# Fused attention and gated-graph loop: the value projection put ahead of the last candidate product

## The chip, the cores and the metric

The kernel runs on one core of a Trainium2 chip. The metric is the device time of one execution in microseconds (us); where several runs are shown it is their median. Everything below was read from one profiled execution of the kernel before the change, beside three timed runs of it.

## What is computed

The input is 64 graphs of 128 nodes with 256 features. Four residual layers follow one another, each on the normalised and rectified state:

```
h = relu(layernorm(x));  x = x + gat(h, adj)
h = relu(layernorm(x));  x = x + attention(h, adj)      # 8 heads of 32, masked by adj
h = relu(layernorm(x));  x = x + gated(h, adj)          # T = 3 steps
h = relu(layernorm(x));  x = x + (adj @ h) @ weight + bias
```

Attention: q, k and v are projections of h; softmax over scores q k / sqrt(32) with the mask; the mix with v; an output projection. One gated step, with in_mat = out_mat = adj:

```
a  = adj @ h
z  = sigmoid([a, a] @ w3.T + h @ u3.T + biases)
r  = sigmoid([a, a] @ w4.T + h @ u3.T + biases)
hv = tanh([a, a] @ w5.T + (r * h) @ u5.T + biases)
h  = (1 - z) * h + z * hv
```

## The kernel before, in words

The 64 graphs are worked on in 16 groups of 4, so that a tile holds 2 chunks of 128 features by 512 tokens. Every f32 operand of a product is kept as two f16 halves (high and low), and each product is three matmuls per chunk (`product`, line 61); so most tiles have a "high" copy, made on ScalarE, and a "low" remainder, made on VectorE or GpSimd.

The attention layer and the gated layer are fused into one software pipeline, `attention_and_gates`. The order of the work is written out by hand, one `body(now)` for each engine, and tied together by semaphores; nothing is scheduled. A body works on several groups at once: the gated layer starts group g, attention scores and mixes group g+2 (`now.now`), and the projections q, k, v are made for group g+3 (`now.front`), while layer norm runs for g+4 (`now.norm`). Bodies run for g = -4 to 17; those for g = 2 to 11 are the hardware loop of two bodies each.

In a body there are three slots, and each runs one gated step: step 1 of group g-1, step 0 of group g, step 2 of group g-1. On TensorE a slot is `neighbours` (a = adj @ h into `a_ps`), `gate_from_h`, `gates_from_a` (w4, then w3 once r has been read) and `candidate` (w5 from a, then u5 from r*h, into the same `a_ps`). Between these stand pieces of attention, `side(p)` for p = 0 to 8: at even p below 8 the scores of one graph (`score_graph`), at odd p `others(now, p // 2)`, which waits until the scores have been masked, mixes one graph, projects one graph's output, and makes the projection q (i = 1) or k (i = 2). Slot 0 also turns a finished group's state (`turn`), and VectorE adds it to x (`finish`, line 905), which the candidate of slot 0 waits for (`x_done`).

Names that are needed below, by engine, with lines:

- TensorE: `project_v` is 24 matmuls of 256 columns into `front_ps`, which lies in two of the four banks of `side_ps`; `score_graph` (L1381) of the next group waits for `v_lo`. `neighbours` waits for `new_ready`, that is, until ScalarE has read the candidate out of `a_ps`.
- ScalarE: `candidate` (tanh, L1148), `v_high` (L1188), `a_high` (L1153), `rows_high` (L1141; once for the attention norm, once for the gated one), `mixed_high` (L1210), `update` (tanh of z, L1176), `exponential` (L1194).
- VectorE: `a_low` (L878), `normalise` (L865, four pieces), `v_low` (L953), `rows_low` (L872), `renew` (L893 and L897, four pieces that give the new h), `mask` (L916), `reset` (L885), `finish` (L905), `others` (L935, L923, L927).
- GpSimd: `bias_x` (L1088), `prob_low` (L1074), `change` (L1041).
- SyncE issues the transposing DMAs (`turn_norm`, `turn_prob`, `turn_mixed`, `turn_state`), in a written order too.

Before the change TensorE makes the v projection at p = 8, after the candidate of slot 2, and it is read out in the next body: on ScalarE behind the tanh of the candidate, on VectorE behind `a_low` and the normalisation for the gated layer. Each engine works through its own list in order.

Of the kernel before, what the change touches and what calls it, by code (L numbers as in the profile page):

```python
# [575 lines left out]
def attention_and_gates(nc, sem, dram, k):  # L576

    with ExitStack() as ctx:
# [94 lines left out]
        masked = sem("att_masked")  # L673
# [168 lines left out]
        def _(dve):  # L842
# [94 lines left out]
            def others(now, i):  # L937
                if now.closing(i):
                    add_out(now.closing(i))
                if now.mixing(i):  # L940
                    normalise_mixed(now.mixing(i))
# [7 lines left out]
            def v_low(at):  # L949
                for c in range(CHUNKS):  # L950
                    dve.wait_ge(v_hi, at.index * CHUNKS + c + 1)
                    to = v[at.parity][:, :, 2 * c:2 * c + 2, :, 0:HEAD]
                    dve.tensor_tensor(to[:, LO], front_ps[:, c, :].rearrange("p (b h e) -> p b h e", b=2, h=HEADS), to[:, HI],  # L953
                                      ALU.subtract).then_inc(v_lo, 1)

            def renorm(now, b):
                if now.late:
                    dve.wait_ge(x_ready, now.late.index * GROUP + b + 1)
                    settle(dve, s)
                    stats(gru, now.late, b)  # L960

            def body(now):
                step, before = now.steps[0], now.before[0]
                if step:
                    a_low(step)
                if now.start:
                    dve.wait_ge(att.rows_lo, (now.norm.index if now.norm else GROUPS) * CHUNKS)
                    normalise(gru, now.start)
                if now.now:
                    v_low(now.now)  # L970
                if now.start:
                    rows_low(gru, now.start, streams[now.g.parity].rows)
                if before:
                    renew(before)
                if now.scored(0):
                    mask(now.scored(0), 0)
                    mask(now.scored(0), 1)
                if step:
                    reset(step)
                if now.ended:  # L980
                    finish(now.ended)
                others(now, 0)
                renorm(now, 0)
                if now.scored(1):
                    mask(now.scored(1), 0)

                step, before = now.steps[1], now.before[1]
                if step:
                    a_low(step)
                if now.scored(1):  # L990
                    mask(now.scored(1), 1)
                if before:
                    renew(before)
                others(now, 1)
                if now.front:
                    project_low(now.front, q_hi, q_lo, qT, k.bias_q)
                if step:
                    reset(step)
                renorm(now, 1)
                if now.scored(2):  # L1000
                    mask(now.scored(2), 0)
                    mask(now.scored(2), 1)
                others(now, 2)

                step, before = now.steps[2], now.before[2]
                if step:
                    a_low(step)
                if now.front:
                    project_low(now.front, k_hi, k_lo, kT, k.bias_k)
                if before:  # L1010
                    renew(before)
                renorm(now, 2)
                if now.scored(3):
                    mask(now.scored(3), 0)
                    mask(now.scored(3), 1)
                if now.norm:
                    for b in range(GROUP):
                        stats(att, now.norm, b)
                    moments(att, now.norm)
                if step:  # L1020
                    reset(step)
                others(now, 3)
                if now.norm:
                    if now.norm.from_group(4):
                        dve.wait_ge(gru.rows_lo, (now.norm.index - 3) * CHUNKS)
                    normalise(att, now.norm)
                renorm(now, 3)
                if now.late:
                    moments(gru, now.late)
                if now.norm:  # L1030
                    rows_low(att, now.norm, att_rows)
# [104 lines left out]
        def _(act):  # L1136
# [75 lines left out]
            def body(now):  # L1212
                step, before = now.steps[0], now.before[0]
                if before:
                    candidate(before)
                if now.now:
                    v_high(now.now)
                if step:
                    a_high(step)
                if now.scored_last():  # L1220
# [65 lines left out]
                    exponential(now.scored(3), 0)  # L1286
                if step:
                    update(step)
                if now.scored(3):
                    exponential(now.scored(3), 1)  # L1290
                if now.norm:
# [7 lines left out]
        def _(pe):  # L1299
# [116 lines left out]

            def others(now, i):
                if now.now:
                    pe.wait_ge(masked, (now.scored(min(i, 3)).n + 1) * 2)
                if i < 4 and now.mixing(i):  # L1420
                    mix_graph(now.mixing(i))
                if i < 4 and now.closing(i):
                    project_out(now.closing(i))
                f = now.front
                if f and i == 1:
                    pe.wait_ge(att_hT_in, (f.index + 1) * HT_DMAS)
                    if f.from_group(1):
                        pe.wait_ge(v_lo, f.index * CHUNKS)
                    project(f, "q", q_ready)
                if f and i == 2:  # L1430
                    pe.wait_ge(q_lo, (f.index + 1) * CHUNKS)
                    project(f, "k", k_ready)
                if f and i == 4:
                    pe.wait_ge(k_lo, (f.index + 1) * CHUNKS)
                    project_v(f)

            def body(now):
                for slot in range(3):
                    step = now.steps[slot]
                    ended = now.ended if slot == 0 else None  # L1440

                    def side(p):
                        if p % 2 == 0 and p < 8 and now.scored(p // 2):
                            score_graph(now, p // 2)
                        elif p % 2 == 1 or p == 8:
                            others(now, p // 2)
                    if step:
                        neighbours(step)
                        gate_from_h(step)
                    side(slot * 3)  # L1450
                    if step:
                        gates_from_a(step)
                    if ended:
                        turn(ended, now.vacated)
                    side(slot * 3 + 1)
                    if step:
                        candidate(step, ended)
                    side(slot * 3 + 2)
# [236 lines left out]
```

## Time and profile before

| | us |
|---|---|
| median of 3 runs | 1522.29 (1522.18 to 1522.39) |
| the profiled execution, its own time | 1527.14 |
| its span, first to last instruction | 1525.2 |
| TensorE busy | 1218.9 (80%) |
| VectorE busy | 1032.3 (68%) |
| ScalarE busy | 876.0 (57%) |
| GpSimd busy | 851.8 (56%) |

The profiled execution took 4.85 us more than the median, and 1.94 us of it lie outside its span. The busy shares are means over layers with different limits: the first layer runs to about 250 us of the trace, the fused loop to about 1330 us, the last layer after it. The mean granted clock of TensorE over the span is 0.927 of its full 2.4 GHz.

### The profile page before, as it was taken

To read this page: it belongs to the slowest core of one execution; us is meant where nothing else is said; L and a number is where in the kernel's file an instruction comes from. 1 tells how busy PE (TensorE), PEld (TensorE's weight loads), DVE (VectorE), ACT (ScalarE), POOL (GpSimd) and SP (SyncE) were. 2 spreads that over 40 slices of the span, in tenths; PEclk is the share of its full clock that TensorE was granted. 3 is DMA by queue.
4 is the path that set the end of the run, shared out by engine and by line. 5 is a ranking of instruction groups with operands and counts; after the bars stand their busy time and mean duration, and the time that the engine had idled before them with its cause. 6 is when DMAs were issued, how large, how long until landed. Compare 5 with 4: busy or idle time off the path is not lost. (4 is left out here: it accounts for less than half of the span.)

```text
span 1525.2 us, 30740 instructions
## 1 busy us (share of the span) xinstructions
PE 1218.9 (80%) x10406; PEld 719.1 (47%) x10406; DVE 1032.3 (68%) x2806; ACT 876.0 (57%) x1771; POOL 851.8 (56%) x779
## 2 busy tenths in 40 slices
PE   0676673455698989989898998989898999996576
PEld 0555561233354555445455444545554555543465
DVE  6788984456748676675867677586777565441797
ACT  1676762444575656657565665656665575442574
POOL 3366663144555656565656656565665666443585
PEclk9999996767899999999999999999999999998799
DMA  4420000244354334435343443533434353210023
GB/s 143 125 70 0 0 1 14 45 84 77 56 91 76 64 63 77 73 59 94 74 63 66 74 74 59 95 68 60 76 63 75 69 80 70 39 28 15 28 90 103
DMA packets 322419, 98.44 MB, mean 65 GB/s; under 512 B 301936, under 2 KB 322160, under 8 KB 322288
## 3 DMA queue, kind: packets, MB, share of 16 engines
q1 hardware_dynamic: 322288, 96.70, 33.1%
q8 instruction: 81, 1.33, 0.4%
q14 instruction: 50, 0.41, 0.1%
HBM read 12.79 MB, written 8.39 MB: 14 GB/s over the span
## 5 line engine op out<-in xcount | busy, mean ns | idle before, releaser
L61 PE MATMUL mid_gate_ps<-mid_aT,w_split 128*128 128x512 f16 x1152 | 281.2, 402 | 8.4 <-ACT mid_r L1163 8.4
L61 PEld LDWEIGHTS mid_gate_ps<-mid_aT,w_split 128*128 128x128 f16 x1152 | 114.5, 103 | 162.1 <-issue 30.8
L1052 POOL TENSOR_TENSOR mid_rh<-mid_r,mid_rh 128x512 f16<-128x512 f32 x96 | 109.7, 1163 | 136.1 <-ACT mid_rh L1169 136.1
L916 DVE CUSTOM_DVE_ANT_0 mid_score<-mid_side_ps,mask_bias 128x128 f32<-128x128 f32 x512 | 114.3, 286 | 79.7 <-PE mid_side_ps L1381 57.9
L1074 POOL TENSOR_TENSOR mid_prob<-mid_score,mid_prob 128x512 f16<-128x512 f32 x128 | 153.0, 1216 | 25.7 <-ACT mid_prob L1203 25.7
L1194 ACT ACTIVATE mid_score<-mid_score,mid_row_min 128x128 f32<-128x128 f32 x512 | 160.5, 391 | 11.7 <-DVE mid_row_min L916 11.6
L1041 POOL TENSOR_TENSOR mid_new<-mid_new,mid_h 128x512 f32<-128x512 f32 x96 | 122.6, 1289 | 58.4 <-ACT mid_new L1148 57.8
L1046 POOL TENSOR_TENSOR mid_hT<-mid_h,mid_hT 128x512 f16<-128x512 f32 x64 | 72.7, 1157 | 133.7 <-ACT mid_hT L1158 133.7
L878 DVE TENSOR_TENSOR mid_aT<-mid_a_ps,mid_aT 128x512 f16<-128x512 f32 x96 | 65.4, 692 | 111.9 <-ACT mid_aT L1153 111.9
L61 PE MATMUL mid_a_ps<-mid_rh,w_split 128*128 128x512 f16 x576 | 132.3, 379 | 4.3 <-POOL mid_rh L1052 4.3
L61 PE MATMUL mid_gate_ps<-mid_hT,w_split 128*128 128x512 f16 x576 | 134.7, 384 | 0.0
L61 PE MATMUL mid_a_ps<-mid_aT,w_split 128*128 128x512 f16 x576 | 132.3, 379 | 2.2 <-DVE x_res L905 2.2
L61 PE MATMUL mid_side_ps<-mid_att_hT,w_split 128*128 128x512 f16 x384 | 97.9, 409 | 23.4 <-DMA mid_att_hT<-mid_att_rows 19.8
L1080 POOL TENSOR_TENSOR mid_mixed_split<-mid_mixed,mid_mixed_split 128x256 f16<-128x256 f32 x64 | 60.1, 939 | 99.2 <-ACT mid_mixed_split L1210 99.2
L1163 ACT ACTIVATE mid_r<-mid_gate_ps,bias_r 128x512 f32<-128x512 f32 x96 | 64.1, 685 | 81.3 <-PE mid_gate_ps L61 81.2
L1381 PE MATMUL mid_side_ps<-mid_kT,mid_qT 32*128 32x128 f16 x1536 | 38.0, 238 | 86.7 <-DVE mid_v L953 43.2
L1148 ACT ACTIVATE mid_new<-mid_a_ps,bias_h 128x512 f32<-128x512 f32 x96 | 64.4, 683 | 73.9 <-PE mid_a_ps L61 73.9
L935 DVE TENSOR_TENSOR x_res<-x_res,mid_side_ps 128x256 f32 (+1 forms) x64 | 26.8, 418 | 108.6 <-PE mid_side_ps L61 108.6
L885 DVE SCALAR_TENSOR_TENSOR mid_r<-mid_r,mid_h 128x512 f32<-128x512 f32 x96 | 75.8, 820 | 27.8 <-ACT mid_r L1163 27.7
L61 PE MATMUL mid_a_ps<-adjT,mid_rows 128*128 128x128 f16 x1152 | 76.1, 223 | 20.9 <-DMA mid_rows<-mid_hT 12.7
L61 PEld LDWEIGHTS mid_a_ps<-mid_rh,w_split 128*128 128x128 f16 x576 | 55.3, 98 | 75.3 <-POOL mid_rh L1052 10.1
L61 PEld LDWEIGHTS mid_a_ps<-mid_aT,w_split 128*128 128x128 f16 x576 | 54.3, 98 | 63.3 <-DVE x_res L905 2.9
(145 smaller groups left out, 2720.4 us busy)
## 6 DMA issues: line engine op xcount, KB each, us to landing
x_res<-in_x SPq DMA_DIRECT2D x16, 512.0 KB, 3.8
out<-x_res SPq DMA_DIRECT2D x16, 512.0 KB, 2.9
raw_weights<-in_weights SPq DMA_DIRECT2D x1, 3328.0 KB, 15.3
mid_probT<-mid_prob SPq DMA_TRANSPOSE x64, 4.5
mid_mixedT<-mid_mixed_split SPq DMA_TRANSPOSE x64, 2.6
rows<-in_rows SPq DMA_DIRECT2D x1, 512.0 KB, 4.1
mid_rows<-mid_hT SPq DMA_TRANSPOSE x32, 5.2
raw_weights<-in_weights SPq DMA_DIRECT2D x1, 256.0 KB, 2.8
```

The costliest lines, as they stand in the source:

```text
L61: last = pe.matmul(out, stationary(a, c), moving(b, c), start=start and c == 0 and n == 0, stop=stop and c == chunks - 1 and n == len(PART ...
L878: dve.tensor_tensor(aT[:, LO, c, :], a_ps[:, c, :], aT[:, HI, c, :], ALU.subtract).then_inc(a_lo, 1)
L885: dve.scalar_tensor_tensor(r[:, c, :], r[:, c, :], 1.0, step.st.h[:, c, :], ALU.add, ALU.mult).then_inc(rh_full, 1)
L916: last = dve.tensor_tensor_reduce(score[x.parity][:, 4 * h + i, :], side_ps[:, i, nodes(h)], k.mask_bias[:, 0, :], -scale, FAR, ALU.add, A ...
L1041: pool.tensor_tensor(new[:, c, :], new[:, c, :], step.st.h[:, c, :], ALU.subtract).then_inc(change_ready, 1)
L1046: pool.tensor_tensor(step.st.hT[:, LO, c, :], step.st.h[:, c, :], step.st.hT[:, HI, c, :], ALU.subtract).then_inc(h_lo, 1)
L1052: pool.tensor_tensor(rh[:, LO, c, :], r[:, c, :], rh[:, HI, c, :], ALU.subtract).then_inc(rh_lo, 1)
L1074: pool.tensor_tensor(prob[x.parity][:, LO, heads(h), :], score[x.parity][:, heads(h), :], prob[x.parity][:, HI, heads(h), :], ALU.subtract ...
L1080: pool.tensor_tensor(mixed_split[j][:, LO, :], mixed[j][:].rearrange("p h e -> p (h e)"), mixed_split[j][:, HI, :], ALU.subtract).then_inc ...
L1148: act.activation(new[:, c, :], a_ps[:, c, :], ACT.Tanh, bias=k.bias_h[:, c:c + 1]).then_inc(new_ready, 1)
L1163: act.activation(r[:, c, :], gate_ps[:, c, :], ACT.Tanh, scale=0.5, bias=k.bias_r[:, c:c + 1]).then_inc(r_ready, 1)
L1194: last = act.activation(score[x.parity][:, i, :], score[x.parity][:, i, :], ACT.Exp, scale=-1.0, bias=row_min[:, x.parity, i:i + 1])
```

## The change

The v projection moves from p = 8 to p = 7, in `others(now, 3)`: it now stands behind the gates of slot 2 and ahead of that slot's candidate. Its two readers move from the next body into the same one: `v_high` on ScalarE to the place after `update` of slot 2, between the two halves of the last exponential, and `v_low` on VectorE to the place after `others(now, 3)`, ahead of the normalisation for attention. Side p = 8 is now empty, so nothing stands between the candidate of slot 2 and the next body's neighbour sums. No instruction is added or dropped except bookkeeping of registers.

```diff
@@ VectorE, body
                 if now.start:
                     normalise(gru, now.start)
-                if now.now:
-                    v_low(now.now)
                 if now.start:
                     rows_low(gru, now.start, streams[now.g.parity].rows)
...
                 others(now, 3)
+                if now.front:
+                    v_low(now.front)
                 if now.norm:
...
@@ ScalarE, body
                 if before:
                     candidate(before)
-                if now.now:
-                    v_high(now.now)
                 if step:
                     a_high(step)
...
                 if step:
                     update(step)
+                if now.front:
+                    v_high(now.front)
                 if now.scored(3):
                     exponential(now.scored(3), 1)
@@ TensorE, others
-                if f and i == 4:
+                if f and i == 3:
                     pe.wait_ge(k_lo, (f.index + 1) * CHUNKS)
                     project_v(f)
@@ TensorE, side
-                        elif p % 2 == 1 or p == 8:
+                        elif p % 2 == 1:
                             others(now, p // 2)
```

On TensorE, at the end of the hardware loop (slot 2 of its second body), the difference is this; `mid_side_ps<-w_split,mid_att_hT` is the v projection, `mid_a_ps<-mid_aT` and `mid_a_ps<-mid_rh` the two halves of the candidate:

```order
 L61 MATMUL mid_side_ps<-mid_v,mid_probT 128x33 x24
 L61 MATMUL mid_side_ps<-w_split,mid_mixedT 128x256 x6
-L61 MATMUL mid_a_ps<-mid_aT,w_split 128x512 x12
-L61 MATMUL mid_a_ps<-mid_rh,w_split 128x512 x12
-L61 MATMUL mid_side_ps<-w_split,mid_att_hT 128x256 x24
+L61 MATMUL mid_side_ps<-w_split,mid_att_hT 128x256 x24
+L61 MATMUL mid_a_ps<-mid_aT,w_split 128x512 x12
+L61 MATMUL mid_a_ps<-mid_rh,w_split 128x512 x12
 L761 REGISTER_ALU
 L761 COMPARE_AND_BRANCH
```

The 24 matmuls of v have moved up past the 24 of the candidate, and the loop's branch now follows the candidate.

On VectorE, at the boundary between two bodies, this is the order of the changed kernel from `others(now, 3)` on:

```order
L927 TENSOR_TENSOR mid_mixed<-mid_side_ps,mid_inv_sum 128x256
L953 TENSOR_TENSOR mid_v<-mid_side_ps,mid_v 128x16x32 x2
L862 REGISTER_ALU
L865 TENSOR_SCALAR mid_normed<-x_res,mid_att_moments,mid_att_rstd 128x256 x4
L851 BN_STATS mid_gru_stats<-x_res 128x6
L859 BN_AGGR mid_gru_moments<-mid_gru_stats 128x2 x4
```

Before, the two instructions of L953 were not there but some ten rows later, behind `a_low` and the normalisation for the gated layer.

On ScalarE this is the order of the changed kernel at the same boundary:

```order
L1176 ACTIVATE mid_z<-mid_gate_ps,bias_z 128x512 x2
L1188 CAST mid_v<-mid_side_ps 128x16x32 x2
L1194 ACTIVATE mid_score<-mid_score,mid_row_min 128x128 x4
L1141 ACTIVATE mid_att_rows<-mid_normed 128x512 x2
L761 UNCONDITIONAL_BRANCH
L761 ISA
L1148 ACTIVATE mid_new<-mid_a_ps,bias_h 128x512
```

L1188 has moved from behind the tanh of the candidate (L1148) to ahead of it, and ahead of `rows_high` (L1141), which keeps its place in front of that tanh.

## Rows read from the trace of the kernel before

**Rows 1.** Waits of TensorE: who waited for whom; total us, times, longest.

```profile
PE mid_side_ps L1381 <- DVE mid_v L953: 43.2, 11, 5.3
...
PE mid_side_ps L1381 <- issue: 29.5, 5, 9.9
...
PE mid_side_ps L61 <- DMA mid_att_hT<-mid_att_rows: 19.8, 1, 19.8
```

**Rows 2.** Timeline, TensorE: start, duration, operation, idle before and its releaser.

```profile
490.85 2.75 PE L61 MATMUL mid_a_ps<-mid_aT,w_split 128*128 128x512 f16 x12
...
530.85 2.75 PE L61 MATMUL mid_a_ps<-mid_aT,w_split 128*128 128x512 f16 x12
533.99 2.76 PE L61 MATMUL mid_a_ps<-mid_rh,w_split 128*128 128x512 f16 x12 [0.39 <-POOL mid_rh L1052]
536.59 2.78 PE L61 MATMUL mid_side_ps<-w_split,mid_att_hT 128*128 128x256 f16 x24
539.21 1.50 PE L61 MATMUL mid_a_ps<-adjT,mid_rows 128*128 128x128 f16 x24
540.55 2.75 PE L61 MATMUL mid_gate_ps<-mid_hT,w_split 128*128 128x512 f16 x12
547.64 0.83 PE L1381 MATMUL mid_side_ps<-mid_kT,mid_qT 32*128 32x128 f16 x24 [4.33 <-DVE mid_v L953]
548.40 7.67 PE L61 MATMUL mid_gate_ps<-mid_aT,w_split 128*128 128x512 f16 x24
...
558.04 2.75 PE L61 MATMUL mid_a_ps<-mid_aT,w_split 128*128 128x512 f16 x12
...
1162.09 2.75 PE L61 MATMUL mid_a_ps<-mid_aT,w_split 128*128 128x512 f16 x12
```

**Rows 3.** Timeline, VectorE, around the same boundary.

```profile
532.21 4.43 DVE L865 TENSOR_SCALAR mid_normed<-x_res,mid_att_moments,mid_att_rstd 128x256 f32 x4
...
540.70 1.36 DVE L878 TENSOR_TENSOR mid_aT<-mid_a_ps,mid_aT 128x512 f16<-128x512 f32 x2 [0.93 <-ACT mid_aT L1153]
541.98 3.99 DVE L865 TENSOR_SCALAR mid_normed<-x_res,mid_gru_moments,mid_gru_rstd 128x256 f32 x4
545.89 1.28 DVE L953 TENSOR_TENSOR mid_v<-mid_side_ps,mid_v 128x512 f16<-128x512 f32 x2
547.09 1.75 DVE L872 SCALAR_TENSOR_TENSOR mid_rows<-mid_normed,mid_rows 128x512 f16<-128x512 f32 x2
...
549.97 1.28 DVE L897 SCALAR_TENSOR_TENSOR mid_h<-mid_new,mid_h 128x512 f32<-128x512 f32 x2
...
552.86 0.68 DVE L885 SCALAR_TENSOR_TENSOR mid_r<-mid_r,mid_h 128x512 f32<-128x512 f32 x1
...
556.67 1.28 DVE L905 TENSOR_TENSOR x_res<-x_res,mid_a_ps 128x512 f32 x2 [1.73 <-PE mid_a_ps L1359]
```

**Rows 4.** Timeline, ScalarE, around the same boundary.

```profile
533.65 1.27 ACT L1194 ACTIVATE mid_score<-mid_score,mid_row_min 128x128 f32<-128x128 f32 x4
536.67 1.15 ACT L1141 ACTIVATE mid_att_rows<-mid_normed 128x512 f16<-128x512 f32 x2 [1.75 <-DVE mid_normed L865]
...
538.87 1.13 ACT L1188 CAST mid_v<-mid_side_ps 128x512 f16<-128x512 f32 x2
...
547.12 0.39 ACT L1210 CAST mid_mixed_split<-mid_mixed 128x256 f16<-128x256 f32 x1
```

**Rows 5.** Timeline, GpSimd, around the same boundary.

```profile
533.90 2.59 POOL L1088 TENSOR_TENSOR x_res<-x_res,attn_bias 128x512 f32 x2
536.45 2.78 POOL L1074 TENSOR_TENSOR mid_prob<-mid_score,mid_prob 128x512 f16<-128x512 f32 x2
```

**Rows 6.** Timeline, VectorE, first body of the pipeline.

```profile
275.90 1.38 DVE L865 TENSOR_SCALAR mid_normed<-x_res,mid_att_moments,mid_att_rstd 128x256 f32<-128x256 f32 x4 [1.52 <-POOL mid_att_rstd L1069]
```

**Rows 7.** Timeline, TensorE, two other idle times.

```profile
876.27 1.74 PE L61 MATMUL mid_a_ps<-adjT,mid_rows 128*128 128x128 f16 x24 [2.29 <-issue]
...
1217.13 0.52 PE L1381 MATMUL mid_side_ps<-mid_kT,mid_qT 32*128 32x128 f16 x24 [3.14 <-issue]
```

More of the change, by code:

```diff
@@ L1418, in others @@
                 if now.now:
-                    pe.wait_ge(masked, (now.scored(min(i, 3)).n + 1) * 2)
-                if i < 4 and now.mixing(i):
+                    pe.wait_ge(masked, (now.scored(i).n + 1) * 2)
+                if now.mixing(i):
                     mix_graph(now.mixing(i))
-                if i < 4 and now.closing(i):
+                if now.closing(i):
                     project_out(now.closing(i))
```

## Prediction

> **What bounds the kernel now.** I read the waits of TensorE first. One wait belongs to this change: the scores of a new group wait for VectorE's low half of v, 43.2 us in 11 times, and 29.5 us more in 5 times at the same line where the profile names no releaser [rows 1]. There are 16 groups and 11 + 5 waits: every group pays once. TensorE's timeline around one boundary between bodies shows what goes with it [rows 2]: candidate, v projection, neighbours and the h part of the gates run without a gap, then TensorE idles 4.33 us, and after it 24 gate matmuls take 7.67 us, where 12 take 2.60 from one start to the next at the full clock (533.99 to 536.59). So 2.5 us more go to a clock at its lower level, 1.2 instead of 2.4 GHz. The boundary I measure is from the w5 half of slot 2's candidate to the w5 half of the next slot 0: 530.85 to 558.04, 27.19 us. From 490.85 to 1162.09 the slot 0 candidates are 10 bodies apart, 67.12 us each, and from 490.85 to 530.85 is 40.00, so the mean boundary is 27.12.
>
> Then I read the engines that feed this wait. VectorE [rows 3] is full from 532.21 on but for a short wait before `a_low`: normalisation for attention, `a_low`, normalisation for the gated layer to 545.97, `v_low` to 547.17, which frees the scores. It goes on without a gap: rows, renewed state, mask to 552.86, `reset`. Only then does TensorE, with its slow gates, hold it up: `finish` waits 1.73 for the turned state and ends at 557.95; the candidate starts at 558.04. So **two chains end within 2 us of each other** at 558.04: TensorE's own, with the stall, and VectorE's. The reader should see that the second is hardly shorter than the first.
>
> **The change, part by part**, in the times of that same boundary.
>
> *TensorE, slot 2.* v runs from 530.85 for 2.62 (536.59 to 539.21), w5 to 536.07. The 0.39 that u5 waited for r*h [rows 2] is covered by v. u5 ends at 538.67; what followed v before now may start 0.54 earlier.
>
> *ScalarE.* `v_high` costs 1.13 in either place. The new place is open at 533.65, when the tanh of z is done and half of v has been there for some 1.5 us; it ends at 534.8, and the last exponential at 536.0. ScalarE idled 1.75 there before [rows 4], so this costs nothing as long as `rows_high` is not ready earlier.
>
> *VectorE, where the price lies.* `v_low` waits for `v_high`: VectorE is free at 532.21 and idles until 534.3, then takes 1.28, to 535.6. The normalisation starts 3.4 us later than before. It took 4.43 beside GpSimd's `bias_x` and `prob_low` [rows 3, 5], and 1.38 with GpSimd idle [rows 6]. Each piece waits out a GpSimd instruction of 1.15 to 1.4. From 535.6, `bias_x` is nearly done and two pieces of `prob_low` remain; I let one piece of four wait for each of these three and run the last freely: 4.3, to 539.9.
>
> *The wait that replaces the old one.* `rows_high` stands in front of the candidate's tanh on ScalarE, and the tanh must read `a_ps` before TensorE may write the neighbour sums there. Both took 538.87 - 536.67 = 2.20 [rows 4]. From 539.95 the first half of the tanh is done at about 541.6. TensorE, ready at 538.67, **waits 2.9 us before the neighbours**. The v projection used to cover this. Then neighbours 1.34 (to 542.95), gates from h 2.6, scores with no wait 0.45: the gates from a start at 546.1 instead of 548.40.
>
> *VectorE again.* `a_high` and `a_low` follow the neighbours: `a_low` ends at 544.5, before 542.06. The normalisation for the gated layer then meets `change` and `prob_low` as before; I take the 3.99 it took: to 548.5, before 545.97. Now the gain: `v_low` is gone from here. `rows_low` waits 0.6 for ScalarE's half and ends at 550.4, before 548.84. Renewing takes 2.4 and masking 1.7 [rows 3] (549.97 to 551.17, twice, and on to 552.86): 554.6. `reset` 1.3, `finish` 1.28 with the turned state already there: 557.2. The candidate of slot 0 starts at 557.3.
>
> *TensorE in the meantime* has room: w4 ends at 548.7, w3 must wait for r, whose tanh stands behind `rows_high` and a 0.39 copy [rows 4] after the normalisation, so until 550.8; the gates end at 553.4, turning at 554.3, mix and output at 555.9. It waits 1.4 for `finish`.
>
> So the boundary is 557.3 - 530.85 = 26.4, against 27.12: **0.7 us gained, 11 times, 7.7 us**. The stall of 43.2 + 29.5 us goes, and others of nearly its size come.
>
> *The last boundary*, at 1217.13 [rows 7], has no normalisation for attention, so the tanh is not late and no new wait comes, but the old chain over `a_low` and the gated normalisation remains; only `v_low`'s 1.28 leaves it, in part. I take 0.6.
>
> *The first four*, without slot 2, held stalls up to 9.9 us [rows 1]. There VectorE's chain again sets the pace. In the first, 5.3 us of stall go, but `rows_low` then stands ahead of the mask; v before the normalisation costs what it saves. The longest stall goes with a later chain, the one at the loop's first gated step (slow gates follow it) should give 3. I take 4 for the four together, bounds -2 and +8.
>
> *Queues.* The transposing DMA of the new group's rows waits for `rows_low`, some 1.6 us later; those behind it in SyncE's queue follow. The projections waited for such a transfer once in the whole trace, before the first group [rows 1]; between bodies TensorE has other work until it lands, and I cost it at nothing. If that cover were gone, 1.6 us a body would be the most.
>
> Sum: 7.7 + 0.6 + 4 = 12.3 us. The profiled execution would go from 1527.14 to 1514.8; the median, 4.85 lower, from 1522.3 to **1510.0**.
>
> *A rule weighed.* Four pieces took 1.38 alone and 4.43 beside GpSimd [rows 3, 6]. The Trainium skill (SBUF — State Buffer, Who interferes with whom) says that a VectorE instruction in a two-port mode and a GpSimd instruction hold a shared port pair one at a time, each for its whole length. That agrees with these rows. By this rule the price of a normalisation is the number of GpSimd instructions it meets, not its own length, and moving it can turn out either way; both ways are rivals below.
>
> **Unknown costs, bounded.** Each normalisation may take from 1.38 (it meets nothing) to 5.2 (each piece waits a whole GpSimd instruction, 1.3 for half of `bias_x` [rows 5]); I took 4.3 and 3.99, nearest the rows at this very place. Both together may thus be 5.5 shorter or 2.1 longer.
>
> **Rivals.**
>
> *R1, the stall simply goes.* Each boundary would be TensorE's own work, about 5.2 + 2.6 + 1.3 + 2.6 + 0.5 + 5.2 + 0.9 + 1.3 = 19.6 us, 7.5 less, 11 times: 1440. For it: TensorE is the busiest engine, and the wait is named. Against: VectorE's chain of 25 us through rows 3 does not get shorter by it, and `rows_high` stands before the tanh.
>
> *R2, a lighter collision.* VectorE's idle 2 us let GpSimd run ahead, so `prob_low` is over earlier and both normalisations are some 2 us shorter together: 1510 - 22 = 1488. For: 1.38 is possible. Against: GpSimd still has two instructions left at 535.6.
>
> *R3, nothing changes.* 0.7 per boundary is the difference of two long sums; if it is nil and the first boundaries give nothing, 1521 to 1522.
>
> *R4, slower.* Place: VectorE between `v_low` and the mask of the next group. The delay of 3.4 before the normalisation reaches the tanh, the neighbours, `a_low` and the second normalisation. With both at 5.2, the chain is 2.1 longer, and each boundary 1.4 longer than now: 11 x 2.1 = 23 above the forecast, 1533. It decides from the point where the two normalisations take 0.7 more than I gave them. For: four such pieces took up to 4.43 with GpSimd full. Against: three GpSimd instructions, not four, remain.
>
> *R5, the clock falls for the new waits.* A 2.29 us idle was followed by neighbour sums of 1.74 instead of 1.50, a 3.14 one by scores at full speed, 0.52 against 0.83 [rows 2, 7]. So a new wait of 2.9 may or may not lower the clock. The gates would take 2 to 3 us more, of which the waits for r and `finish` (2.1 and 1.4) hide most. At 0.5 a boundary 1515; it is inside the forecast's own range, 1500 to 1519. In a sentence apart: the Trainium skill (TensorE: Matmul & The Clock Gate, Part 1) says that throttled is the default state and activity releases it, which the slow gates after 4.33 us of idle agree with.
>
> **How the numbers follow.** Forecast with R5 0.53, R3 0.12, R4 0.22, R2 0.10, R1 0.03. A measurement of this kernel can tell about 0.2%, 3 us. Faster: 0.53 + 0.10 + 0.03 = 0.66; within 0.2%: 0.12; slower: 0.22. The forecast's own range is 1500 to 1519. The range that is to hold 8 in 10 takes in R2, R3 and most of R4: 1488 to 1532.
>
> **What would show it.** Right: the wait of the scores for `mid_v` L953 is gone; at `mid_a_ps` neighbour sums a wait of 2 to 4 us for the tanh L1148 appears in each body; w3 waits for `mid_r` 1 to 2 us and the candidate for `x_res` L905 about 1; VectorE idles about 2 us before L953; the boundary is 26 to 27. Wrong: no wait before the neighbours (R1); a normalisation for attention well under 3.5 us (R2) or over 5 (R4); or a boundary that is longer while every wait is as forecast, which would mean a chain that I have not seen.

## The result, and the profile after

The changed kernel takes 1513.37 us (median of 4, 1511.91 to 1514.53) against 1522.34 before (4 runs): ratio 0.994, 95% interval 0.9923 to 0.9958, 9.0 us less. Forecast were 12.3 less, 1510.0. Timed once more beside other kernels it took 1510.92 against 1521.37, ratio 0.9926 (0.9899 to 0.9952).

First the waits of TensorE in the changed kernel (total us, times, longest):

```profile
PE mid_side_ps L61 <- DVE mid_row_min L916: 43.9, 21, 10.3
...
PE mid_a_ps L61 <- ACT mid_new L1148: 23.7, 11, 2.2
PE mid_gate_ps L61 <- ACT mid_r L1163: 22.4, 28, 2.1
...
PE mid_a_ps L61 <- DVE x_res L905: 11.5, 15, 1.0
...
PE mid_side_ps L1381 <- DVE mid_v L953: 1.5, 1, 1.5
```

The wait of the scores for v, 43.2 us and more [rows 1], is down to 1.5. In its place stand four others: for the tanh that frees `a_ps` (11 times, one for each full boundary), for r, for the masked scores and for `finish`. Each boundary meets all four, and none of them lasts longer than 2.2 us there, where the old one lasted 4.3; the 10.3 for the masked scores lies in the first bodies. TensorE's timeline at the boundary that answers to [rows 2]:

```profile
523.98 2.78 PE L61 MATMUL mid_side_ps<-w_split,mid_att_hT 128*128 128x256 f16 x24
526.60 2.75 PE L61 MATMUL mid_a_ps<-mid_aT,w_split 128*128 128x512 f16 x12
529.19 2.75 PE L61 MATMUL mid_a_ps<-mid_rh,w_split 128*128 128x512 f16 x12
534.10 1.51 PE L61 MATMUL mid_a_ps<-adjT,mid_rows 128*128 128x128 f16 x24 [2.15 <-ACT mid_new L1148]
...
538.14 0.51 PE L1381 MATMUL mid_side_ps<-mid_kT,mid_qT 32*128 32x128 f16 x24
538.58 2.76 PE L61 MATMUL mid_gate_ps<-mid_aT,w_split 128*128 128x512 f16 x12
542.68 2.76 PE L61 MATMUL mid_gate_ps<-mid_aT,w_split 128*128 128x512 f16 x12 [1.33 <-ACT mid_r L1163]
...
547.37 0.76 PE L61 MATMUL mid_side_ps<-mid_v,mid_probT 128*128 128x33 f16 x24 [1.05 <-DVE mid_row_min L916]
...
549.58 4.34 PE L61 MATMUL mid_a_ps<-mid_aT,w_split 128*128 128x512 f16 x12 [0.80 <-DVE x_res L905]
```

v now leads; nothing lies between u5 and the neighbour sums but a wait. From v to the candidate of slot 0 is 549.58 - 523.98 = 25.60 us, against 27.19 in [rows 2]. In the last row the clock has fallen (the granted clock is 0.50 from 549.5 to 552.7): 12 matmuls take 4.34 instead of 2.75, and this row, unlike the slow gates of before, has nothing beside it that would hide it.

VectorE, ScalarE and GpSimd at the same place:

```profile
527.39 1.29 DVE L953 TENSOR_TENSOR mid_v<-mid_side_ps,mid_v 128x512 f16<-128x512 f32 x2 [1.61 <-ACT mid_v L1188]
528.59 3.70 DVE L865 TENSOR_SCALAR mid_normed<-x_res,mid_att_moments,mid_att_rstd 128x256 f32 x4
...
536.88 3.62 DVE L865 TENSOR_SCALAR mid_normed<-x_res,mid_gru_moments,mid_gru_rstd 128x256 f32 x4
541.25 1.29 DVE L872 SCALAR_TENSOR_TENSOR mid_rows<-mid_normed,mid_rows 128x512 f16<-128x512 f32 x2 [0.76 <-ACT mid_rows L1141]
```

```profile
532.32 1.15 ACT L1141 ACTIVATE mid_att_rows<-mid_normed 128x512 f16<-128x512 f32 x2 [3.31 <-DVE mid_normed L865]
533.38 1.25 ACT L1148 ACTIVATE mid_new<-mid_a_ps,bias_h 128x512 f32<-128x512 f32 x2
```

```profile
526.99 2.50 POOL L1088 TENSOR_TENSOR x_res<-x_res,attn_bias 128x512 f32 x2
529.44 2.38 POOL L1074 TENSOR_TENSOR mid_prob<-mid_score,mid_prob 128x512 f16<-128x512 f32 x2
...
535.21 2.49 POOL L1041 TENSOR_TENSOR mid_new<-mid_new,mid_h 128x512 f32<-128x512 f32 x2
537.66 2.37 POOL L1074 TENSOR_TENSOR mid_prob<-mid_score,mid_prob 128x512 f16<-128x512 f32 x2
```

VectorE idles 1.61 us before `v_low`, the normalisation for attention comes behind it, ScalarE waits 3.31 us for that, and the tanh that TensorE needs starts at 533.38, though its sum was complete by 531.9. Both normalisations are shorter than in [rows 3]: 3.70 for 4.43 and 3.62 for 3.99.

**Where the time went.** The two profiled spans differ by 13.2 us, in four parts. The first layer, which the change does not touch, ends 2.6 us earlier (the first projection starts at 258.94 instead of 261.52). From there to the first candidate of slot 0: 159.46 for 163.22, 3.8 less. From there over 11 periods to 1149.39 (before 1162.09): 730.99 for 737.35, 6.4 less. The rest: 0.5 less.

A second profile of each kernel (e8 of the one before, e11 of the changed one) gives the same picture: 1.9 us in the first layer, 2.5 up to the first candidate of slot 0, 6.4 over the 11 periods, 0.2 in the rest, 11.0 in all. So in the profiles some 9 to 11 us are gained behind the first layer, where the change is. Where the first layer's 1.9 to 2.6 come from is not shown. The two profiles of the kernel before have its end at 261.52 and 260.82, the two of the changed kernel at 258.94 and 258.95, and the experiments below, which leave that layer alone as well, anywhere from 258.2 to 263.1.

For all kernels I read two things from TensorE's timeline: the **boundary**, from the first of v and w5 of slot 2 to w5 of the next slot 0, mean of 11, and the **period** between the candidates of slot 0, mean of 10. What is left of a period is 40.0 us, or 41.6 where the clock is low in that w5 (in e9 and e10 also values between the two).

| kernel | boundary | period | median us | ratio, 95% interval |
|---|---|---|---|---|
| before | 27.03 | 67.12 | 1522.34 | |
| before, second profile (e8) | 26.74 | 66.79 | 1521.83 (one run) | |
| changed | 25.85 | 66.54 | 1513.37 | 0.994 (0.9923 to 0.9958) |
| changed, again (e11) | 25.85 | 66.21 | 1510.92 | 0.9926 (0.9899 to 0.9952) |
| e1: before, v_low ahead of gated norm | 24.95 | 65.19 | 1500.73 | 0.9851 (0.9824 to 0.9879) |
| e2: matmuls alone moved | 26.85 | 66.91 | 1524.42 | 1.0023 (1.0006 to 1.004) |
| e3: v_low behind attention norm | 24.22 | 64.42 | 1493.26 | 0.9827 (0.9799 to 0.9855) |
| e4: rows_high behind the tanh | 25.84 | 66.22 | 1512.26 | 0.9937 (0.9916 to 0.9957) |
| e5: v_low last in the body | 24.45 | 64.46 | 1493.49 | 0.9801 (0.9781 to 0.9821) |
| e6: v_high ahead of z | 25.54 | 65.90 | 1511.09 | 0.9927 (0.9899 to 0.9955) |
| e7: small bias | 24.14 | 64.48 | 1497.75 | 0.9834 (0.9815 to 0.9852) |
| e9: e3, bias_x in the next body | 26.29 | 66.71 | 1517.36 | 0.9978 (0.9951 to 1.0006) |
| e10: e5, bias_x in the next body | 25.36 | 66.55 | 1515.74 | 0.9964 (0.9945 to 0.9983) |
| e12: e5, bias_x in slot 0 | 23.19 | 64.84 | 1495.45 | 0.9796 (0.9745 to 0.9847) |

### The profile page after: what moved, and what is told of

Same layout as the page of the kernel before. It is cut to its first block and busy times, and to the rows that moved or that the text cites. A ratio compares the mean times of both kernels' runs of the same rounds, so it can differ in the third digit from the quotient of the medians.

```text
span 1512.0 us, 30720 instructions
## 1 busy us (share of the span) xinstructions
PE 1204.9 (80%) x10406; PEld 710.8 (47%) x10406; DVE 995.7 (66%) x2806; ACT 872.4 (58%) x1771; POOL 834.9 (55%) x779
## 3 DMA queue, kind: packets, MB, share of 16 engines
q8 instruction: 81, 1.33, 0.4%
## 5 line engine op out<-in xcount | busy, mean ns | idle before, releaser
L61 PE MATMUL mid_gate_ps<-mid_aT,w_split 128*128 128x512 f16 x1152 | 263.3, 381 | 28.0 <-ACT mid_r L1163 22.4
L61 PEld LDWEIGHTS mid_gate_ps<-mid_aT,w_split 128*128 128x128 f16 x1152 | 108.5, 98 | 169.1 <-ACT mid_r L1163 37.1
L1074 POOL TENSOR_TENSOR mid_prob<-mid_score,mid_prob 128x512 f16<-128x512 f32 x128 | 148.3, 1179 | 20.9 <-ACT mid_prob L1203 20.9
L61 PE MATMUL mid_a_ps<-mid_aT,w_split 128*128 128x512 f16 x576 | 139.0, 393 | 11.5 <-DVE x_res L905 11.5
L1169 ACT CAST mid_rh<-mid_r 128x512 f16<-128x512 f32 x96 | 57.3, 616 | 95.7 <-DVE mid_r L885 95.7
L1148 ACT ACTIVATE mid_new<-mid_a_ps,bias_h 128x512 f32<-128x512 f32 x96 | 64.4, 682 | 69.1 <-PE mid_a_ps L61 69.1
L1080 POOL TENSOR_TENSOR mid_mixed_split<-mid_mixed,mid_mixed_split 128x256 f16<-128x256 f32 x64 | 47.3, 739 | 94.4 <-ACT mid_mixed_split L1210 94.4
L61 PEld LDWEIGHTS mid_a_ps<-adjT,mid_rows 128*128 128x128 f16 x1152 | 70.1, 101 | 49.9 <-ACT mid_new L1148 28.3
```

The source lines that it names most:

```text
L61: last = pe.matmul(out, stationary(a, c), moving(b, c), start=start and c == 0 and n == 0, stop=stop and c == chunks - 1 and n == len(PART ...
L1074: pool.tensor_tensor(prob[x.parity][:, LO, heads(h), :], score[x.parity][:, heads(h), :], prob[x.parity][:, HI, heads(h), :], ALU.subtract ...
L1080: pool.tensor_tensor(mixed_split[j][:, LO, :], mixed[j][:].rearrange("p h e -> p (h e)"), mixed_split[j][:, HI, :], ALU.subtract).then_inc ...
L1148: act.activation(new[:, c, :], a_ps[:, c, :], ACT.Tanh, bias=k.bias_h[:, c:c + 1]).then_inc(new_ready, 1)
L1169: act.copy(rh[:, HI, c, :], r[:, c, :]).then_inc(rh_hi, 1)
```

## The experiments

**e1, the kernel before with one line moved.** It asks whether VectorE's chain was a second bound beside the stall.

```diff
                 if step:
                     a_low(step)
+                if now.now:
+                    v_low(now.now)
                 if now.start:
                     normalise(gru, now.start)
-                if now.now:
-                    v_low(now.now)
```

> The kernel before the change, with only VectorE's v_low moved: ahead of the normalisation for the gated layer instead of behind it. Theory (VectorE's chain sets the boundary between bodies nearly as late as TensorE does): the wait of the scores for L953 goes or falls below 1 us, the mask of the new group ends as late as before, and the boundary from the v projection's place to the slot 0 candidate falls from 27.1 to about 25, so 1496 to 1506 us. Rival (the stall and its slow clock are all there is): the boundary falls to 20 or 21, about 1450 us.

Measured: 1500.73 us, within the theory's range; the wait for L953 is 3.6 us in 9 times, 0.4 the longest, and the boundary is 24.45 in seven of eleven cases. The rival's 20 or 21 us is out: with the stall gone, 2 to 3 us of each boundary go and the rest is held by other waits. From 440 to 1140 us TensorE now waits for these:

```profile
PE mid_gate_ps L61 <- ACT mid_r L1163: 17.8, 22, 1.7
PE mid_side_ps L61 <- DVE mid_row_min L916: 11.9, 11, 1.2
PE mid_a_ps L61 <- DVE x_res L905: 8.3, 11, 1.0
```

They are three of the four of the changed kernel. This small edit is worth some 20 us, about twice the change; unlike the change, it does not delay the normalisation for attention.

The other four boundaries take some 25.4, one of them 27.1. They are the four at which the hardware loop jumps back. TensorE idles 1.65 to 2.14 us there ahead of the neighbour sums, and the profile names no releaser (7.1 us in 4 times, as `issue`). The kernel before has the same idle times in both its profiles, 7.5 and 7.2 us in 4 times, one of them in [rows 7]. The three profiles in which the v projection stands right before the jump have them, the others do not; why is not shown.

**e2, the matmuls without their readers.** Against the kernel before:

```diff
-                if f and i == 4:
+                if f and i == 3:
-                        elif p % 2 == 1 or p == 8:
+                        elif p % 2 == 1:
```

> TensorE's v projection moved as in the change, its readers v_high and v_low left where they were in the next body. Theory: no new wait for the tanh L1148 (below 0.5 us), since VectorE's normalisation for attention starts at its old time, but the scores still wait for L953 some 4 us; time within 4 us of before, 1518 to 1526. Rival (it is the place of the matmuls, covering the wait for r*h and giving TensorE room, that gained 9 us): 1513.

Measured: 1524.42, ratio 1.0023 (1.0006 to 1.004), no gain. The scores wait for L953 as before and longer, from 440 to 1140 us 48.1 us in 10 times, 4.9 the longest, against 37.9 in 10 times and 4.3. The place of the matmuls gained nothing by itself; what gained is that v is read out a body earlier.

**e3, v_low behind the normalisation for attention.** Against the changed kernel:

```diff
                 others(now, 3)
-                if now.front:
-                    v_low(now.front)
                 if now.norm:
...
                     normalise(att, now.norm)
+                if now.front:
+                    v_low(now.front)
```

> The changed kernel, with v_low one place later on VectorE, behind the normalisation for attention. Theory (the 1.6 us of VectorE's idle and the 1.3 of v_low, put ahead of that normalisation, delay the tanh and so the neighbour sums): the wait of 2.15 us for L1148 falls below 0.5, the boundary from 25.8 to about 24, 1485 to 1498 us. Rival (VectorE's total work sets the boundary, wherever v_low stands): the new wait goes but the boundary stays above 25, 1508 to 1514.

Measured: 1493.26, ratio 0.9827, the boundary 24.05 to 24.6. TensorE and VectorE there:

```profile
526.96 2.75 PE L61 MATMUL mid_a_ps<-mid_rh,w_split 128*128 128x512 f16 x12
529.55 1.79 PE L61 MATMUL mid_a_ps<-adjT,mid_rows 128*128 128x128 f16 x24
```

```profile
523.46 4.12 DVE L865 TENSOR_SCALAR mid_normed<-x_res,mid_att_moments,mid_att_rstd 128x256 f32 x4
527.50 1.28 DVE L953 TENSOR_TENSOR mid_v<-mid_side_ps,mid_v 128x512 f16<-128x512 f32 x2
```

No wait before the neighbour sums, and none of VectorE for v. The normalisation takes 0.4 more and starts at once. So of the changed kernel's boundary some 1.6 us were the price of putting `v_low` first.

**e4, the same wait taken away on ScalarE.** `rows_high` for attention goes behind the tanh:

```diff
                 if before:
                     candidate(before)
+                if now.front:
+                    rows_high(att, now.front, att_rows)
...
-                if now.norm:
-                    rows_high(att, now.norm, att_rows)
```

> The changed kernel, with ScalarE's rows_high for attention moved behind the tanh of the candidate (into the next body), so that the tanh no longer waits for VectorE's normalisation. Theory: the wait for L1148 goes, a_low ends some 1.4 us earlier, 1494 to 1504 us. Rival (VectorE's rows_low for attention, which waits for rows_high, becomes the late one and the boundary stays): 1509 to 1515.

Measured: 1512.26, and here **my theory fell and the rival's time held**: the wait for L1148 is gone, the boundary is what it was. The rows say where it went:

```profile
534.75 1.79 PE L61 MATMUL mid_a_ps<-adjT,mid_rows 128*128 128x128 f16 x24
...
545.53 4.45 PE L61 MATMUL mid_gate_ps<-mid_aT,w_split 128*128 128x512 f16 x12 [3.26 <-ACT mid_r L1163]
```

```profile
537.40 1.28 DVE L878 TENSOR_TENSOR mid_aT<-mid_a_ps,mid_aT 128x512 f16<-128x512 f32 x2
538.60 4.75 DVE L865 TENSOR_SCALAR mid_normed<-x_res,mid_gru_moments,mid_gru_rstd 128x256 f32 x4
```

```profile
537.02 1.34 POOL L1069 TENSOR_TENSOR mid_gru_rstd<-mid_gru_var_eps,minus_half 128x4 f32<-128x4 f32 x1
538.34 2.54 POOL L1041 TENSOR_TENSOR mid_new<-mid_new,mid_h 128x512 f32<-128x512 f32 x2
540.84 2.36 POOL L1074 TENSOR_TENSOR mid_prob<-mid_score,mid_prob 128x512 f16<-128x512 f32 x2
```

TensorE is 2.15 us earlier and gives it all back in the wait for r, which grows from 1.33 to 3.26 with slow matmuls behind it. The tanh of r stands behind the rows of the second normalisation. That starts 1.25 us earlier after v than in the changed kernel, as the theory had it, but takes 4.75 instead of 3.62 and so ends only 0.1 earlier. Its end hangs on GpSimd: it waits out both instructions of `change` and both of `prob_low`, and ends at 543.35, 0.15 after `prob_low`. These come when rstd is done, at 538.36, and rstd follows the moments, which come after the first normalisation. The rival's own cause, a late `rows_low`, did not come: `a_low` stands behind it and was early.

So two paths lead from the first normalisation to the end of the second, over the tanh and `a_low`, and over the moments and GpSimd. My chain for the changed kernel had left the second path out. There too the second normalisation ends just behind `prob_low`, at 540.50 against 540.03.

**e5, v_low last.** Against e3, behind the moments and `rows_low`:

```diff
                     rows_low(att, now.norm, att_rows)
+                if now.front:
+                    v_low(now.front)
```

> The changed kernel, with v_low still later on VectorE: behind the moments for the gated norm and rows_low for attention, last in its body. Theory (what counts is how early GpSimd gets the moments, and so how early it is through with rstd and change, ahead of the second normalisation): the second normalisation falls from 4.1 us (in the run with v_low behind the first) to 3.1 or so, the boundary from 24.05 to 23 to 23.5, 1480 to 1489 us. Rival (a_low waits for TensorE there, so 1.3 us more or less ahead of it change nothing): boundary 24.0, 1491 to 1496.

Measured: 1493.49, boundary 24.45; the rival was nearer. The second normalisation stayed at 4.11. The moments did come earlier, but GpSimd was still at `prob_low`:

```profile
526.92 2.77 POOL L1074 TENSOR_TENSOR mid_prob<-mid_score,mid_prob 128x512 f16<-128x512 f32 x2
529.66 0.65 POOL L1065 TENSOR_TENSOR mid_gru_var_eps<-mid_gru_moments,eps 128x4 f32<-128x4 f32 x1
```

Its boundary is 0.2 longer than that of e3, but none of its 11 candidates is slow, where e3 has two; the two come out alike. Its clock does fall at 5 of the 11 boundaries, but some 6 us ahead of w5, within w3, and there the later waits cover it: those boundaries are no longer than the others.

**e6, is it the idle time or the collision?** `v_high` ahead of the tanh of z on ScalarE.

```diff
+                if now.front:
+                    v_high(now.front)
                 if step:
                     update(step)
-                if now.front:
-                    v_high(now.front)
```

> The changed kernel, with v_high ahead of the tanh of z on ScalarE, so that v_low can start 1.1 us earlier and VectorE idles 0.5 us instead of 1.6. Theory A (the idle time is the price): the neighbour sums wait 1.1 us less, boundary 24.7, about 1501 us. Theory B (the price of the normalisation is the number of GpSimd instructions it meets, and started earlier it meets a fourth one): it takes 4.4 to 4.9 us instead of 3.70, ends within 0.3 us of where it did, boundary 25.4 to 25.9, 1509 to 1516.

Measured: 1511.09, between the two and nearer to B. VectorE still idles 0.96 us, as `v_high` now waits for TensorE to finish v, so the first normalisation starts 0.56 earlier after v and not 1.1. It takes 4.01 instead of 3.70 and ends 0.25 earlier; the wait for the tanh is 2.0 at most instead of 2.2, and the boundary 25.35 in seven of eleven cases instead of 25.6. It met three whole instructions of GpSimd, as in the changed kernel, not a fourth: what it lost is that its last piece no longer ran freely behind `prob_low`. So of 0.56 us earlier, 0.31 went back to GpSimd, and only the rest arrived.

**e7, fewer instructions to meet.** GpSimd adds attention's bias to 8 of 256 features; the output leaves it out for the others.

```diff
-                    xs = k.x[:, bass.ds(at.index * GROUP + 2 * i, 2), :]
-                    pool.tensor_tensor(xs, xs, k.attn_bias[:].broadcast_to([P, 2, FEATURES]), ALU.add)
+                    xs = k.x[:, bass.ds(at.index * GROUP + 2 * i, 2), 0:8]
+                    pool.tensor_tensor(xs, xs, k.attn_bias[:, :, 0:8].broadcast_to([P, 2, 8]), ALU.add)
```

> The changed kernel, with GpSimd adding attention's bias to 8 of 256 features only, so the output leaves the bias of the others out and bias_x takes 0.3 us or less instead of 2.5. Theory (GpSimd's instructions beside the normalisation for attention lengthen it): it ends 1.0 to 1.5 us earlier, the wait for the tanh falls from 2.15 to about 0.9, boundary 24.4 to 24.8, 1497 to 1504. Rival (GpSimd is off this path): boundary 25.6 to 25.8 and 1510 to 1515.

Measured: 1497.75; the first normalisation takes 2.15 instead of 3.70, the wait for the tanh 0.7 at most, the boundary is 24.04 in most cases, 1.6 shorter, more than the theory had. This shows most plainly that GpSimd, 55% busy, stands on this path: not as an engine that is waited for but as one that VectorE collides with.

**e8, the kernel before once more.**

> The kernel before once more, for a second profile. The fused loop should repeat to 0.5 us from its first projection to its last candidate; if the first layer is what differs from run to run, its end lies up to 3 us elsewhere (258.9 against 261.5 us in the two traces so far), and the boundaries of 26.0 to 28.3 us come in another order, as the clock falls elsewhere.

The boundaries run from 25.95 to 28.25 in another order than in the first profile, and the first projection starts at 260.82. But the loop did not repeat to 0.5 us: its period is 66.79 instead of 67.12, some 3.3 us over ten bodies. Of these, 2.2 lie in the gates after the stall, 76.6 us over the 11 boundaries against 78.9, by where the clock is low. So the profile that the prediction was made from had a slower loop than this one: of the 5.3 us between the two executions, 3.3 lie in the loop, 1.0 ahead of it and 0.7 in the first layer.

**e9 and e10, making room for the second normalisation.** On e3 and on e5, `bias_x` goes to where GpSimd idles most:

```diff
                 if now.mixed_last():
                     mixed_low(now.mixed_last())
+                if now.late:
+                    bias_x(now.late)
...
-                    bias_x(now.now)
                     prob_low(now.scored(2))
```

> The run with v_low behind the normalisation for attention (24.05 us boundary), and bias_x moved on GpSimd from ahead of prob_low into the next body, behind mixed_low, where GpSimd idles some 5 us. Theory (GpSimd's prob_low and so its rstd and change were late behind bias_x and meet the second normalisation): rstd and change come about 2 us earlier, the second normalisation takes 3.1 us instead of 4.1, boundary 23.0 to 23.5, 1478 to 1487 us. Rival (bias_x only meets other VectorE work in its new place, renew and mask): boundary 24 or more, 1492 to 1500.

> The run with v_low last in VectorE's body (24.45 us boundary), with bias_x moved in the same way. There the earlier moments found GpSimd still busy with prob_low. Theory: now rstd follows the moments at once, change ends ahead of the second normalisation, which takes 3.1 us instead of 4.1; boundary 23.2 to 23.6, 1479 to 1487 us. Rival as in the other run: 24 or more, 1492 to 1500.

Measured: 1517.36 and 1515.74, **both worse than what they were built on by 22 to 24 us**. In e9 the theory failed at once: the second normalisation takes 4.14 as before. In e10 it takes 3.23, and that half of the theory held. The rival named what took it back, but both times are well above its 1500:

```profile
529.69 3.23 DVE L865 TENSOR_SCALAR mid_normed<-x_res,mid_gru_moments,mid_gru_rstd 128x256 f32 x4
...
534.89 2.84 DVE L893 SCALAR_TENSOR_TENSOR mid_new<-mid_z,mid_new 128x512 f32<-128x512 f32 x2
537.65 2.35 DVE L897 SCALAR_TENSOR_TENSOR mid_h<-mid_new,mid_h 128x512 f32<-128x512 f32 x2
```

```profile
535.46 3.39 POOL L1088 TENSOR_TENSOR x_res<-x_res,attn_bias 128x512 f32 x2
```

The renewal takes 5.19 from 534.89 on, where it took 1.76 and 1.28 in e5: it has two operands in SBUF and GpSimd's `bias_x` now runs beside it. TensorE waits for it before it turns the state, in e10 1.6 us each time. GpSimd's idle time was not idle for VectorE. This was in my expectation as a rival only. In e9 the longer boundary, 26.29 for 24.22, is nearly the whole loss. In e10 it is less than half, 25.36 for 24.45; the rest is the clock, which is low in each of the 11 w5 behind it, wholly or in part (3.3 to 4.6 us instead of 2.75).

**e12, the gap in which both are idle.** On e5, `bias_x` in slot 0, between `mixed_low` of the first mix and `change` of slot 1.

```diff
                 if now.mixing(0):
                     mixed_low(now.mixing(0))
+                if now.now:
+                    bias_x(now.now)
...
                 if now.now:
-                    bias_x(now.now)
                     prob_low(now.scored(2))
```

> The run with v_low last in VectorE's body (24.45 us boundary, 1493 us), with bias_x on GpSimd in slot 0 instead, behind mixed_low of the first mix and ahead of change of slot 1, where GpSimd idles some 2.7 us and VectorE is idle as well. Theory (a GpSimd instruction costs what it meets on VectorE): the second normalisation takes 3.2 us instead of 4.1 as in the run with bias_x behind mixed_low, and the renewal 3.0 us instead of the 5.2 that it took there; boundary 23.4 to 23.8, 1480 to 1488 us. Rival (bias_x delays change of slot 1, and the projections behind it): boundary 23.5 but the rest of the period above 40.0 us, 1490 or more.

```profile
532.85 3.23 DVE L865 TENSOR_SCALAR mid_normed<-x_res,mid_gru_moments,mid_gru_rstd 128x256 f32 x4
...
538.05 1.76 DVE L893 SCALAR_TENSOR_TENSOR mid_new<-mid_z,mid_new 128x512 f32<-128x512 f32 x2
539.74 1.28 DVE L897 SCALAR_TENSOR_TENSOR mid_h<-mid_new,mid_h 128x512 f32<-128x512 f32 x2
```

Both mechanisms held: 3.23, and 1.76 and 1.28. The boundary is the shortest of all, 23.19. The time is not: 1495.45. TensorE's timeline shows why:

```profile
538.26 2.76 PE L61 MATMUL mid_gate_ps<-mid_aT,w_split 128*128 128x512 f16 x12 [0.94 <-ACT mid_r L1164]
...
542.95 0.75 PE L61 MATMUL mid_side_ps<-mid_v,mid_probT 128*128 128x33 f16 x24 [1.05 <-DVE mid_row_min L916]
...
545.16 4.44 PE L61 MATMUL mid_a_ps<-mid_aT,w_split 128*128 128x512 f16 x12 [0.80 <-DVE x_res L905]
```

After each of the 11 boundaries w5 runs at the lower clock (granted 0.50 from 545.3 to 548.5), 1.6 us more, and 11 x 1.6 = 18 us are gone; the rest of the period is 41.6 each time. The rival's number came true by another cause than the one it named: `change` of slot 1 is not late. One of the four runs took 1480.7. It has no profile by rows, but its mean granted clock is on record: 0.945, where the other three have 0.935 to 0.936. So the clock stayed up more in it, and this run is within the theory's 1480 to 1488.

**e11** repeats the changed kernel.

> The changed kernel once more, for a second profile on one chip with the two others. The waits for the tanh (2.15 us) and for r repeat in each of the 11 boundaries, 25.6 or 26.1 us; what differs is only after which of them the clock of TensorE is low, so the mean period stays between 66.2 and 66.8 us and the ratio to before between 0.991 and 0.996.

It held: 25.58 or 26.1, mean period 66.21, ratio 0.9926; w5 is slow after two boundaries here, after four in the first profile.

## Why the prediction was right, and where it was off

The direction, the kind of each new wait and the likeliest case held. By its steps, in the times of the predicted boundary (6.87 us lie between the two timelines):

- *v_high and v_low*: VectorE through with v at 535.6 forecast, 535.55 measured. The 1.13 of v_high did cost nothing.
- *The first normalisation*: 4.3 forecast, 3.70 measured. Mis-sized by 0.6. It met the three instructions of GpSimd that were forecast, but the first of them, half of `bias_x`, had been running for some 0.4 us when the normalisation began, and they were shorter, 2.50 and 2.38 for the two pairs where it had been 2.59 and 2.78 [rows 5]. e7 and e6 show the price at one and at three whole instructions, 2.15 and 4.01.
- *The new wait before the neighbour sums*: 2.9 forecast, 2.15 measured, in all 11 boundaries.
- *The second normalisation*: 3.99 forecast, 3.62 measured.
- *Waits for r, the mask and finish*: 2.1, 0.3 and 1.4 forecast; 1.33, 1.05 and 0.80 measured.
- *The boundary*: 26.4 forecast, 25.6 measured, 25.85 in the mean, so below the 26 to 27 that were named as a sign. The gain is 1.2 us a boundary, not 0.7, so 13 us, not 7.7. At the seven boundaries without a jump back it is 0.8, 26.53 to 25.70, close to the forecast. At the four where the loop jumps back it is 1.8, 27.9 to 26.1: TensorE's idle of 1.65 to 2.29 us without a releaser is gone, for which the prediction had no term. In the second pair of profiles these gains are 0.8 and 1.0.
- *The clock* took back the difference. Rival R5 was priced at 0.5 a boundary on the ground that the gates would be slow and that the waits for r and `finish` would hide it. It fell in another place: in w5, behind the wait for `finish`, where nothing hides it, 1.6 us each after 4 of 11 boundaries (2 of 11 in e11). At the last two boundaries it fell in the neighbour sums, 2.14 and 2.72 us instead of 1.51, which cost 0.1 and at most 0.7. The place and price of the slow clock is the step that missed. So steady state gave 6.4 us, near the 7.7, from two errors that offset each other, and that is luck. In e11 and e8 it is the same: 9.7 us by the boundaries, 3.2 back by the clock, 6.4 in all.
- *The first four boundaries*: 4 forecast, 3.8 measured, 2.5 in the second pair. The stalls of up to 9.9 us went, and waits for the mask of up to 10.3 came, as VectorE's chain would have it.
- *The last boundary*: 0.6 forecast, it is 0.2 longer instead (22.99 for 22.80).

R1 is refuted by e1: with the stall all but removed by one moved line, the boundary does not fall to 20. R4's collision did not come: no normalisation took its 5.2, the nearest is 4.75 in e4. That a VectorE chain lengthened by GpSimd can take back a whole gain, e9 shows in another place. R2 went part of the way, 1.1 of its 2 us. The rule of the Trainium skill (SBUF — State Buffer, Who interferes with whom) that VectorE in a two-port mode, or with two operands in SBUF beside a GpSimd instruction that reads SBUF, and GpSimd exclude each other for a whole instruction agrees with 2.15, 3.70 and 4.01 us for the same four pieces, and with 1.76 and 2.84 for the renewal. What the prediction's chain did not have is the second path, over the moments and GpSimd's rstd. The number hardly suffered, as the two paths are about equally long here, but in e4 the forecast built on that chain was wrong.

Not settled: why the clock falls at all 11 boundaries in e12, and always just at w5, but at only 5 in e5, and there in w3, though e5 has the longer single wait (up to 2.3 us for r).

## What to carry to other kernels

When a stall has a name, look at what the waiting engine would meet next if it were gone: here a second chain ended within 2 us of it, and removing the stall by moving work onto that chain gave 9 us (ratio 0.994). The same change with one VectorE instruction pair behind the critical normalisation instead of ahead of it gave some 27 (ratio 0.9827). Whether a low-priority instruction stands before or behind the one that others wait for matters more than which body it is in. And an idle gap of GpSimd cost VectorE nothing only where VectorE was idle too (e12). Nor did VectorE lose time where one of its operands lies in PSUM: `v_low` took 1.29 beside `bias_x`, and 1.28 elsewhere.

The versions with `v_low` behind the normalisation (e3, e5) beat both kernels, 1493 us.

## What the runs showed of the hardware

- The same four pieces of a VectorE normalisation took 1.38 with GpSimd idle [rows 6], and 2.15, 3.70, 4.01 and 4.75 us beside one, three, three and four GpSimd instructions; the pieces that met one ended some 0.15 us after it. A renewal of four pieces took 3.0 or 5.2.
- TensorE's clock fell to its lower level behind an idle time of 2.29 us ([rows 7]; granted 0.50 from 877.5 to 880.7), and behind waits of 0.94, 1.05 and 0.80 us at one boundary (e12, 11 of 11), but not after a single one of 3.14 [rows 7]. In e5, with waits of up to 2.3 for r, it fell at 5 of 11 boundaries and not at the other six. Where it fell decided the price: nothing in w3 of e5, 1.6 us each time in w5. The shortest boundary of all was not the fastest kernel for this reason.
- The same kernel's loop differs by 3.3 us between two executions (before and e8), the changed kernel's by 3.3 too (after and e11, two slow w5 fewer), without any change in the code. Their first layers differ by 0.7 and 0.01.
